# First group of a selective scan: weight scaling moved to ScalarE, all z pairs ahead of the first scan, GpSimd's products summed two slots late

## The chip, the cores and the metric

The kernel runs on one core of a Trainium2 chip. The metric is the device time of one execution in microseconds (us), as the median of several runs. The engines are TensorE (PE in the profile, its weight loads PEld), VectorE (DVE), ScalarE (ACT), GpSimd (POOL) and SyncE (SP), which issues the DMA transfers. Each engine works through its own queue in order and waits on semaphores that the others raise.

## What is computed

One block of a transformer-like net in float32: cross attention with quantised projections, a Mamba layer and a quantised gated FFN, each with a layer norm ahead and a residual behind. The Mamba layer is the one that the change is about (32 sequences of 64 tokens, model width 512, inner width 1024, 16 states):

```python
xn = x * rsqrt(mean(x * x) + EPS) * norm_w
x_inner, z = split(einsum('bld,ed->ble', xn, in_proj_w))
xc = silu(causal_conv4(x_inner, conv_w) + conv_b)
x_ssm = einsum('bld,ed->ble', xc, x_proj_w)          # 16 B, 16 C, 1 step size
dt = softplus(x_ssm[..., -1:] * dt_w + dt_b)
A = -exp(A_log)
# for each token t, h of 1024 x 16:
h = exp(dt_t * A) * h + (dt_t * u_t) * B_t           # u = xc
y_t = sum(h * C_t, axis=-1) + D_param * u_t
out = einsum('ble,de->bld', y * silu(z), out_proj_w) + residual
```

## The kernel before

Three stages follow one another, each a block at whose end the engines meet: attention (`xattn`), the Mamba layer (`mamba`) and the FFN. In attention a unit is 128 tokens; the last unit ends with a chain on VectorE: add a bias (L381), find the row maxima (L327), scale (L328, L329) and round and clip (L330 to L332); TensorE turns the result, ScalarE copies it to `ointT` (L469), TensorE projects it, and VectorE adds it to the residual `xres`. At that time the SP queue has already loaded `winT`, the input projection of the Mamba layer (L745), and GpSimd multiplies its four 128x2048 parts by the norm's weights (L269).

The Mamba layer works in eight groups of 256 tokens. Of each group the eight chunks of 128 inner channels are prepared and then scanned. Preparation of a group:

- two token halves are scaled by ScalarE (`yr`, L1109), turned by TensorE (L1263) and copied to `xnT` (L1122)
- four x pairs (two chunks each) are projected by TensorE (L1249), padded and begun by ScalarE (L1128, L1131), convolved by VectorE (L983), passed through tanh by ScalarE (L1137) and finished by VectorE to `uT` (L990)
- `uT` is projected to 33 rows (L1281); ScalarE copies them out (L1176) and SP writes them to memory and reads them back spread over the partitions: the step sizes as `dtrow` (L883), B and C as `bc` (L893)
- softplus of the step sizes, in two halves of four chunks: four ScalarE steps (L1153, L1156, L1158 with a table load, L1161) and an addition on VectorE (L996) give `dtT`
- four z pairs are projected by TensorE into the PSUM tile `psP`, passed through tanh by ScalarE (L1143) and finished by VectorE to `zs` (L974)
- two steps of ScalarE prepare the residual (L1115, `carry`)

The scan has 32 slots in a group, four for each chunk, with four of the 16 states in a slot. In slot s GpSimd makes the input (L917) in a ring of eight buffers `hs`; ScalarE makes the decays in the PSUM tile `psA`, two buffers, two slots ahead (L1095, L1099); VectorE scans (L1003); and the product with C is made by VectorE (L1011), in every second slot of four (s % 4 == 1) by GpSimd (L933). TensorE then adds the product to `psY` by a matmul with half the identity (L1227), and VectorE gates the finished chunk with z (L1018). While group g is scanned, group g + 1 is prepared, step by step at slots that lists fix (`XSLOT`, `ZSLOT`, `PSLOT`, `DSLOT`); the functions `prepare(g, s, p)` of the engines issue what stands in slot s. TensorE issues a slot's preparation ahead of its sum. GpSimd takes up the product of slot s behind its input of slot s + 4.

Group 0 has nothing to be prepared under. Its slots 0 to 31 of preparation run ahead of the first scan, with x pairs in the banks of `psA`. Its z pairs stand at the slots of `ZFIRST`: two ahead of the first scan, two at slots 0 and 2 of group 0's own scan, where the second half of its softplus also lies (`OFFSET`). Two lines couple them with the preparation of group 1: ScalarE copies a turned first half only when all z pairs of the group before are projected, and TensorE's queue holds the last z pair behind the sum of slot 1.

```python
act.wait_ge(zt_done, NP * g)              # turned(g, 0), L1120
pe.wait_ge(hc2_made, EC * g + k + 1)      # add_states, slot s % 4 == 1, L1223
pool.wait_ge(ns_done, SLOTS * g + s - RING + 1)   # drive(g, s), L916
```

Of the kernel before, what the change touches and what calls it, by code (L numbers as in the profile page):

```python
# [8 lines left out]
ALU = mybir.AluOpType  # L9
ACT = mybir.ActivationFunctionType  # L10
# [8 lines left out]
NS = 16  # L19
KC = 4  # L20
F = 2048
DC = D // P
# [62 lines left out]
def xattn(nc, io, c, xres, statsout, w):  # L85
# [6 lines left out]
    with ExitStack() as ctx:  # L92
# [120 lines left out]
        def _(pool):  # L213
# [53 lines left out]
            pool.wait_ge(w["win_in"], 16)  # L267
            for k in range(DC):
                ins = pool.tensor_scalar(w["win"][:, k, :], w["win"][:, k, :], w["vec"][:, k:k + 1], None, ALU.mult)  # L269
            ins.then_inc(w["win_scaled"], 1)  # L270

# [163 lines left out]
        def _(act):  # L435
# [88 lines left out]
            unit(U - 1, 1, after=False)  # L524
            ointT_out(U - 1)

# [172 lines left out]
TG = 2 * P  # L699
BG = TG // L  # L700
NG = NT // TG
EC = DI // P
NQ = 4
# [6 lines left out]
ZFIRST = [19, 21, SLOTS, SLOTS + 2]  # L710
# [10 lines left out]
BEHIND = 4  # L721
EARLY = 4
# [74 lines left out]
def mamba(nc, io, c, xres, statsin, statsout, w, w1_in):  # L797

    with ExitStack() as ctx:
# [56 lines left out]

        def turn(g, a):

            if a and type(g) is int and g == 0:
                return psP[:].rearrange("p n t -> p (n t)")  # L860
            return psO[:]
# [41 lines left out]
        def _(pool):  # L903
# [52 lines left out]
        def _(dve):  # L956
# [12 lines left out]
            def finish_z(g, j, p, first):  # L969

                dve.wait_ge(zth_made, NP * g + j + 1)
                if not first:
                    dve.wait_ge(out_done, 2 * (g - 1))
                dve.scalar_tensor_tensor(zs[p][:, PAIR * j:PAIR * j + PAIR, :], thz[:], 1.0, psP[:], ALU.add, ALU.mult).then_inc(zs_made, 1)  # L974
# [55 lines left out]
            def prepare(g, s, p):  # L1030

                first = type(g) is int and g < 2
                first0 = type(g) is int and g == 0
                if s - 2 in XSLOT:
                    convolve(g, XSLOT.index(s - 2))
                if s - 2 in (ZFIRST if first0 else ZSLOT):
                    finish_z(g, (ZFIRST if first0 else ZSLOT).index(s - 2), p, first)
# [26 lines left out]
            for s in range(SLOTS):  # L1064
                prepare(0, s, 0)
                complete(0, s, 0)
# [12 lines left out]
        def _(act):  # L1079
# [59 lines left out]
            def tanh_z(g, j, first):  # L1139
                act.wait_ge(zt_done, NP * g + j + 1)  # L1140
                if j or not first:
                    act.wait_ge(zs_made, NP * g + j)
                act.activation(thz[:], psP[:], ACT.Tanh, scale=0.5).then_inc(zth_made, 1)  # L1143
# [19 lines left out]

            def prepare(g, s, p):
# [9 lines left out]
                if s == PSLOT[1]:  # L1174
                    act.wait_ge(xp_done, g + 1)
                    act.copy(xss, psO[0:2 * NS + 1, 0:TG]).then_inc(xss_made, 1)  # L1176
                if s in (ZFIRST if first else ZSLOT):
                    tanh_z(g, (ZFIRST if first else ZSLOT).index(s), first)
# [21 lines left out]
            for s in range(SLOTS):  # L1200
                prepare(0, s, 0)
# [12 lines left out]
        def _(pe):  # L1214
            def add_states(g, s, p):

                k = s // 4
                if s % 4 == 0:
                    if not (type(g) is int and g == 0 and k < 2):
                        pe.wait_ge(gate_made, EC * g + k - 1)  # L1220
                    pe.matmul(psY[:, k % 2, 0:TG], diag[:, k, :], uT[p][:, k, :], start=True, stop=False)
# [4 lines left out]
                for n in range(NQ):  # L1226
                    ins = pe.matmul(psY[:, k % 2, 0:TG], half[:], hs[:, s % RING, n, :],  # L1227
                                    start=False, stop=(s % 4 == 3 and n == NQ - 1))
# [17 lines left out]
            def project_in(out, k):  # L1246
# [4 lines left out]
                return ins  # L1251

            def prepare(g, s, p):
# [31 lines left out]
                if s in (ZFIRST if first else ZSLOT):  # L1285
                    j = (ZFIRST if first else ZSLOT).index(s)
# [4 lines left out]
                    project_in(psP[:, 0, :], EC + PAIR * j)  # L1291
                    project_in(psP[:, 1, :], EC + PAIR * j + 1).then_inc(zt_done, 1)
# [582 lines left out]
```

## Time and profile before

| | |
|---|---|
| runs of the kernel before | 2249.04, 2255.59, 2257.16 us (median 2255.59) |
| profiled execution | 2259.54 us, of which the span from the first to the last instruction is 2257.8 |
| busy in the span | TensorE 83%, VectorE 76%, ScalarE 54%, GpSimd 49% |
| attention | from 0 to about 811 us |
| Mamba: preparation of group 0 | about 811 to 864.5 |
| Mamba: scans | 864.5 to about 1810 |
| FFN and its weights | about 1810 to 2258 |

Times in a timeline are us from the span's start. A row gives the start, the time taken, the engine, the line, the operation, what it writes and reads, how many such instructions were merged, and in brackets how long the engine had stood idle before and what ended that. A share of busy time says little over the whole span, since each stage has its own limit; it is read stage by stage.

### The profile page before, as it was taken

The page shows a single profiled execution, that of the slowest core. Times are in us where ns is not written, and L with a number is a line of the kernel's source. Part 1 is how long each engine was busy: PE and PEld are TensorE (multiplying, and loading weights), DVE is VectorE, ACT ScalarE, POOL GpSimd, SP SyncE. Part 2 cuts the span into 40 slices and gives each one's busy share as a digit, 9 for nine tenths or more (in the row PEclk, how much of TensorE's full clock was granted, in tenths as well). Part 3 has the DMA queues.
Part 4 walks back from the last instruction along what each step waited for, and adds up shares of the span by engine and source line. Part 5 has one row for each costly group of instructions (what it writes and reads, how often), then busy time and mean ns, then how long its engine had stood idle before and what let it go on. Part 6 is the DMA issues. An engine that isn't in the chain of part 4 may idle for free. (4 is left out here: it accounts for less than half of the span.)

```text
span 2257.8 us, 28329 instructions
## 1 busy us (share of the span) xinstructions
PE 1874.7 (83%) x8877; PEld 1437.7 (64%) x8910; DVE 1714.9 (76%) x2171; ACT 1211.5 (54%) x2613; POOL 1113.0 (49%) x573
## 2 busy tenths in 40 slices
PE   5889999899999755789898898989898864577777
PEld 4778888788878634567766676667766652234443
DVE  5555545545554554999999999999999995898885
ACT  2333333333334325685766758585766654666665
POOL 3221122212120326687777878777777971344442
PEclk9899999999999977999999999999999997798888
DMA  7000001000010102020100102020201204000000
GB/s 255 19 19 19 19 19 37 19 19 19 20 36 0 75 2 76 1 78 1 63 16 33 47 4 75 1 79 1 70 9 41 112 1 177 0 14 14 14 14 19
DMA packets 27422, 86.58 MB, mean 38 GB/s; under 512 B 4408, under 2 KB 5696, under 8 KB 23616
## 3 DMA queue, kind: packets, MB, share of 16 engines
q1 hardware_dynamic: 27328, 85.45, 10.6%
q8 instruction: 44, 0.72, 0.1%
q14 instruction: 50, 0.41, 0.1%
HBM read 80.98 MB, written 4.46 MB: 38 GB/s over the span
## 5 line engine op out<-in xcount | busy, mean ns | idle before, releaser
L1227 PE MATMUL psY<-hs,half_ident 128*128 128x256 f32 x2048 | 529.6, 408 | 135.8 <-POOL hs L933 74.9
L917 POOL TENSOR_TENSOR hs<-duT,bc 128x1024 f32<-128x1024 f32 x256 | 596.1, 2358 | 1.6 <-POOL duT L925 1.5
L1227 PEld LDWEIGHTS psY<-hs,half_ident 128*128 128x128 f32 x2048 | 408.1, 204 | 241.8 <-POOL hs L933 87.3
L1003 DVE TENSOR_TENSOR_SCAN psA<-psA,hs 128x1024 f32<-128x1024 f32 x192 | 439.5, 2289 | 38.5 <-ACT psA L1099 30.8
L1099 ACT ACTIVATE psA<-dtT,decay 128x252 f32<-128x252 f32 x1024 | 423.6, 460 | 0.2
L360 DVE TENSOR_REDUCE nmax<-psS 128x2 f32<-128x512 f32 x128 | 88.4, 691 | 273.8 <-PE psS L599 273.4
L477 ACT ACTIVATE prob<-psS,nmax 128x256 f32<-128x256 f32 x256 | 107.5, 471 | 311.5 <-DVE nmax L360 311.5
L933 POOL TENSOR_TENSOR hs<-hs,bc 128x1024 f32<-128x1024 f32 x64 | 156.6, 2446 | 191.9 <-DVE hs L1003 191.7
L1011 DVE TENSOR_TENSOR hs<-psA,bc 128x1024 f32<-128x1024 f32 x192 | 233.8, 1218 | 4.5
L242 POOL COPY qblk<-qT 32x512 f32<-32x512 f32 x64 | 38.8, 606 | 394.8 <-DVE qT L353 392.8
L1249 PE MATMUL psP<-xnT,winT 128*128 128x256 f32 x960 | 219.8, 382 | 5.3 <-DVE zs L974 5.1
L1249 PEld LDWEIGHTS psP<-xnT,winT 128*128 128x128 f32 x960 | 183.4, 192 | 36.1 <-issue 5.3
L627 PE MATMUL psO<-val,probT 128*128 128x66 f32 x1024 | 133.5, 275 | 40.3 <-DVE on L374 40.2
L1504 POOL TENSOR_TENSOR hg<-hh,g3B 128x512 f32<-128x512 f32 x64 | 95.0, 1485 | 145.6 <-DVE hh L1563 77.4
L1095 ACT COPY psA<-nil 128x16 f32<-128x16 f32 x256 | 44.1, 172 | 223.5 <-DVE hs L1011 213.8
L627 PEld LDWEIGHTS psO<-val,probT 128*128 128x128 f32 x1024 | 127.6, 196 | 43.8 <-DVE on L374 43.3
L1003 DVE TENSOR_TENSOR_SCAN hs<-psA,hs 128x1024 f32<-128x1024 f32 x64 | 145.9, 2280 | 0.0
L599 PE MATMUL psS<-kT,qblk 128*128 128x256 f32 x512 | 145.1, 408 | 0.0
L220 POOL CAST ctx_hi<-ctx_raw 128x2048 fp32r<-128x2048 f32 x16 | 32.8, 2049 | 192.9 <-DMA ctx_raw<-in_ctxT 192.9
L1241 PE MATMUL psO<-woutT,zs 128*128 128x512 f32 x256 | 117.2, 593 | 1.4 <-DVE xres L1025 0.9
L1751 PE MATMUL psG<-w0b,aT 128*128 128x512 bf16 x241 | 71.0, 408 | 50.2 <-DVE hh L1563 46.1
L586 PE MATMUL psK<-ctx_hi,wkv_hi 128*128 128x512 f32 x256 | 91.2, 483 | 15.9 <-DVE wkv_lo L281 15.9
(229 smaller groups left out, 3324.7 us busy)
## 6 DMA issues: line engine op xcount, KB each, us to landing
bc<-ssm_rows SPq DMA_DIRECT2D x64, 512.0 KB, 3.8
ctx_raw<-in_ctxT SPq DMA_DIRECT2D x16, 1024.0 KB, 4.8
w_raw<-in_w SPq DMA_DIRECT2D x2, 4096.0 KB, 18.1
xres<-in_x SPq DMA_DIRECT2D x4, 1024.0 KB, 14.6
winT<-in_win SPq DMA_DIRECT2D x1, 4096.0 KB, 12.4
winT<-in_w SPq DMA_DIRECT2D x1, 4096.0 KB, 14.8
out_x<-out_row SPq DMA_DIRECT2D x16, 256.0 KB, 2.0
wkv_raw<-in_wkvT SPq DMA_DIRECT2D x2, 1024.0 KB, 10.2
```

What stands on the lines that cost most here:

```text
L477: ins = act.activation(prob[:, i % 2, j, :], psS[:, i % 2, j * LC:(j + 1) * LC], ACT.Exp, bias=nmax[:, i % 2, j:j + 1])
L599: ins = pe.matmul(psS[:, i % 2, j * LC:(j + 1) * LC], qblk[p][:, k, b, 2 * j:2 * j + 2, :].rearrange("p h t -> p (h t)"), kT[p][:, k, b * ...
L627: ins = pe.matmul(o_pairs[:, q // DC, q % DC, :], probT[:, i % 2, 2 * j + m, :], val[p][:, 2 * b + m, 2 * q:2 * q + 2, :].rearrange("p h e ...
L917: pool.tensor_tensor(hs[:, s % RING], duT[:, s // 4, :].unsqueeze(1).to_broadcast([P, NQ, TG]), bc[:, 0, q * NQ:(q + 1) * NQ, :], ALU.mult ...
L933: pool.tensor_tensor(h, h, bc[:, 1, POOLQ * NQ:(POOLQ + 1) * NQ, :], ALU.mult).then_inc(hc2_made, 1)
L1003: dve.tensor_tensor_scan(b if s % 4 == POOLQ else a, a, b, 0.0, ALU.mult, ALU.add).then_inc(scan_made, 1)
L1011: dve.tensor_tensor(hs[:, s % RING], psA[:, s % 2].rearrange("p n b t -> p n (b t)"), bc[:, 1, q * NQ:(q + 1) * NQ, :], ALU.mult).then_inc ...
L1099: ins = act.activation(psA[:, s % 2, n, :, 1:L], d, ACT.Exp, scale=decay[:, k, m:m + 1])
L1227: ins = pe.matmul(psY[:, k % 2, 0:TG], half[:], hs[:, s % RING, n, :], start=False, stop=(s % 4 == 3 and n == NQ - 1))
L1241: ins = pe.matmul(psO[:], zs[p][:, k, a * P:(a + 1) * P], w["wout"][:, k, :], start=(k == 0), stop=(k == EC - 1))
L1249: ins = pe.matmul(out, w["win"][:, m, k * P:(k + 1) * P], xnT[:, m, :], start=(m == 0), stop=(m == DC - 1))
L1504: pool.tensor_tensor(hg[:, r], hh[:, s % 2, :], g3B[:, r], ALU.mult).then_inc(hg_made, 1)
```

## The change

Scaling of `winT` leaves GpSimd. ScalarE does it at the end of attention, in four passes, two ahead of its last copy of attention (`ointT_out`) and two behind it.

Group 0's preparation is written out on VectorE, ScalarE and TensorE, in place of the slots. All four z pairs stand ahead of the first scan. For that the second and third go to banks of `psA` that x pairs 0 and 1 have left (`zbank`), and `ZFIRST` is gone. The two residual steps of ScalarE stand behind the tanh of x pairs 1 and 2.

In all groups TensorE sums in another order. The diagonal term of a chunk opens it at its first slot (`begin_states`); slot 0's product is summed at slot 0, none at slot 1, slot 2's at slot 2, and those of slots 1 and 3 at slot 3, behind the preparation of that slot. GpSimd's wait for a free ring buffer counts by that order (`SUMMED`).

```diff
@@ GpSimd, end of attention
-            pool.wait_ge(w["win_in"], 16)
-            for k in range(DC):
-                ins = pool.tensor_scalar(w["win"][:, k, :], w["win"][:, k, :], w["vec"][:, k:k + 1], None, ALU.mult)
-            ins.then_inc(w["win_scaled"], 1)
@@ ScalarE, end of attention
+            def scale_win(k):
+                act.activation(w["win"][:, k, :], w["win"][:, k, :], ACT.Copy, scale=w["vec"][:, k:k + 1]).then_inc(w["win_scaled"], 1)
+
+            act.wait_ge(w["in"], 64)
+            act.wait_ge(w["win_in"], 16)
+            scale_win(0)
+            scale_win(1)
             ointT_out(U - 1)
+            scale_win(2)
+            scale_win(3)
@@ tables
-ZFIRST = [19, 21, SLOTS, SLOTS + 2]
+SUMS = [[4 * (s // 4) + r for r in ([0], [], [2], [1, 3])[s % 4]] for s in range(SLOTS)]
+SUMMED = [r for late in SUMS for r in late]
+        def zbank(g, j):
+            if type(g) is int and g == 0 and j in (1, 2):
+                return bank(0, j - 1)
+            return psP[:]
@@ GpSimd, drive
-                    pool.wait_ge(ns_done, SLOTS * g + s - RING + 1)
+                    f, r = (g, s - RING) if s >= RING else (g - 1, s - RING + SLOTS)
+                    pool.wait_ge(ns_done, SLOTS * f + SUMMED.index(r) + 1)
@@ VectorE, ahead of group(0, 0)
-            for s in range(SLOTS):
-                prepare(0, s, 0)
-                complete(0, s, 0)
+            for j in range(NP):
+                convolve(0, j)
+                finish_u(0, j, 0)
+                if j == 2:
+                    finish_z(0, 0, 0, True)
+            for j in range(1, NP - 1):
+                finish_z(0, j, 0, True)
+            softplus(0, 0)
+            finish_z(0, NP - 1, 0, True)
@@ ScalarE, ahead of the first decays
-            for s in range(SLOTS):
-                prepare(0, s, 0)
+            for a in range(2):
+                turned(0, a, True)
+            for j in range(NP):
+                pad(0, j)
+                tanh_x(0, j)
+                if j == 2:
+                    tanh_z(0, 0, True)
+                if 0 < j < NP - 1:
+                    carry(0, j - 1)
+            tanh_z(0, 1, True)
+            rows_out(0)
+            soften(0, 0, 0)
+            soften(0, 0, 1)
+            tanh_z(0, 2, True)
+            soften(0, 0, 2)
+            soften(0, 0, 3)
+            tanh_z(0, 3, True)
@@ TensorE, group
-                    if type(g) is int and g == 0:
-                        prepare(g, s + SLOTS, p)
                     if after:
                         prepare(g + 1, s, 1 - p)
-                    add_states(g, s, p)
+                    if s % 4 == 0:
+                        begin_states(g, s // 4, p)
+                    for r in SUMS[s]:
+                        add_states(g, r)
@@ TensorE, ahead of group(0, 0)
-            for s in range(SLOTS):
+            for s in range(XSLOT[-1] + 1):
                 if s == XSLOT[0]:
-                    pe.wait_ge(w["win_scaled"], 1)
+                    pe.wait_ge(w["win_scaled"], DC)
                 prepare(0, s, 0)
+            pe.wait_ge(xnT_made, 2)
+            project_z(0, 0)
+            pe.wait_ge(u_made, 1)
+            project_z(0, 1)
+            for s in PSLOT:
+                prepare(0, s, 0)
+            project_z(0, 2)
+            pe.wait_ge(zs_made, 1)
+            project_z(0, 3)
```

What this makes of the queues. ScalarE before, from the last x pair's tanh to the first scan's decays of group 0 (`thx` is the x tanh, `thz` the z tanh, `yr` here the 33 rows, `log1p` and `dtT` softplus):

```order
L1137 ACTIVATE thx<-psA 128x512
L1176 COPY yr<-psO 33x256
L1143 ACTIVATE thz<-psP 128x512 x2
L1153 ACTIVATE log1p<-dtrow,vec 128x256 x4
L1156 ACTIVATE log1p<-log1p 128x1024
L1158 ACT_TABLE_LOAD
L1158 ACTIVATE log1p<-log1p 128x1024
L1161 ACTIVATE dtT<-dtrow,vec 128x256 x4
L1095 COPY psA<-nil 128x16
L1099 ACT_TABLE_LOAD
```

Both z tanh of this stretch stand between the 33 rows and softplus; two more follow in the scan. The same stretch of ScalarE in the changed kernel:

```order
L1156 ACTIVATE thx<-psA 128x512
L1162 ACTIVATE thz<-psA 128x512
L1185 COPY yr<-psO 33x256
L1172 ACTIVATE log1p<-dtrow,vec 128x256 x4
L1175 ACTIVATE log1p<-log1p 128x1024
L1162 ACTIVATE thz<-psA 128x512
L1177 ACT_TABLE_LOAD
L1177 ACTIVATE log1p<-log1p 128x1024
L1180 ACTIVATE dtT<-dtrow,vec 128x256 x4
L1162 ACT_TABLE_LOAD
L1162 ACTIVATE thz<-psP 128x512
L1114 COPY psA<-nil 128x16
```

The second z tanh has moved ahead of the rows, the third into softplus and the fourth behind it. TensorE before, at the first two chunks of group 0's scan (`psY` from `diag_skip` opens a chunk, `psY` from `hs` is a sum of four matmuls, `psP` from `xnT` a z or x pair, `psO` from `yr` a turned half of group 1):

```order
L1221 MATMUL psY<-uT,diag_skip 128x256
L1227 MATMUL psY<-hs,half_ident 128x256 x4
L1263 MATMUL psO<-ident,yr 128x128 x4
L1227 MATMUL psY<-hs,half_ident 128x256 x4
L1249 MATMUL psP<-xnT,winT 128x256 x8
L1263 MATMUL psO<-ident,yr 128x128 x4
L1227 MATMUL psY<-hs,half_ident 128x256 x4
L1249 MATMUL psP<-xnT,winT 128x256 x8
L1227 MATMUL psY<-hs,half_ident 128x256 x4
L1221 MATMUL psY<-uT,diag_skip 128x256
L1227 MATMUL psY<-hs,half_ident 128x256 x12
```

The first of the two `psP` rows is the last z pair of group 0, the second x pair 0 of group 1. The same place of TensorE in the changed kernel:

```order
L1256 MATMUL psY<-uT,diag_skip 128x256
L1266 MATMUL psY<-hs,half_ident 128x256 x4
L1307 MATMUL psO<-ident,yr 128x128 x8
L1266 MATMUL psY<-hs,half_ident 128x256 x4
L1288 MATMUL psP<-xnT,winT 128x256 x8
L1266 MATMUL psY<-hs,half_ident 128x256 x8
L1256 MATMUL psY<-uT,diag_skip 128x256
L1266 MATMUL psY<-hs,half_ident 128x256 x8
```

The z pair is gone, and the sum of slot 1 has moved from ahead of slot 2 to behind the x pair, beside that of slot 3.

## Rows read from the trace of the kernel before

**Rows 1.** Stretches: us; PE, PEld, DVE, ACT, POOL busy (count); PEclk; DMA; GB/s.

```profile
864.50:908.00 43.50, 27.56 (x98) 21.62 (x98) 26.09 (x22) 26.11 (x58) 31.19 (x14) 0.74 0.00 1
908.00:1790.00 882.00, 777.61 (x3150) 601.65 (x3151) 848.65 (x708) 609.51 (x1476) 691.46 (x302) 0.96 0.12 40
```

**Rows 2.** Timeline, end of attention: start, us, engine, line, operation, [idle before <-releaser].

```profile
778.95 0.59 ACT L486 COPY probT<-psT 128x512 f32<-128x512 f32 x1 [1.56 <-PE psT L611]
...
781.88 22.00 POOL L269 TENSOR_SCALAR winT<-winT,vec 128x2048 f32<-128x2048 f32 x4
...
783.09 3.04 DVE L381 TENSOR_TENSOR on<-on,bvB 128x512 f32<-128x512 f32 x1
...
798.62 5.54 DVE L332 TENSOR_SCALAR oint<-on 128x512 bf16<-128x512 f32 x1
...
804.93 0.59 ACT L469 COPY ointT<-psM 128x512 bf16<-128x512 bf16 x1 [25.39 <-PE psM L635]
...
810.83 1.52 ACT L1109 ACTIVATE yr<-xres,mv_mamba,ln_small 128x512 f32<-128x512 f32 x2 [5.31 <-PEq L92]
```

**Rows 3.** Timeline of DVE, first and last normalising instruction of an ordinary unit.

```profile
680.66 0.69 DVE L381 TENSOR_TENSOR on<-on,bvB 128x512 f32<-128x512 f32 x1
...
683.48 0.43 DVE L332 TENSOR_SCALAR oint<-on 128x512 bf16<-128x512 f32 x1
```

**Rows 4.** Groups of ACT by line: busy us, mean ns; idle before.

```profile
L440 ACT CAST wkv_hi<-wkv_raw 128x2048 fp32r<-128x2048 f32 x2 | 3.8, 1900 | 6.4 <-DMA wkv_raw<-in_wkvT 6.4
```

**Rows 5.** The load of winT: its issue in the timeline; KB and us to landing.

```profile
756.77 0.39 SPq L745 DMA_DIRECT2D winT<-in_win  x1
...
winT<-in_win SPq DMA_DIRECT2D x1, 4096.0 KB, 12.4
```

**Rows 6.** Timeline, preparation of group 0: a residual step, the issue for dtrow.

```profile
826.86 0.81 ACT L1115 ACTIVATE xres<-xres,ln_small 128x512 f32<-128x512 f32 x1
...
844.67 0.34 SPq L883 DMA_DIRECT2D dtrow<-ssm_rows  x1
```

**Rows 7.** The tile dtrow from 800 to 870 us, its transfer.

```profile
DMA to landing us min/median/max: 4.3/4.3/4.3
```

**Rows 8.** Timeline: second z tanh, softplus, first scan.

```profile
851.43 0.60 ACT L1143 ACTIVATE thz<-psP 128x512 f32<-128x512 f32 x1 [4.53 <-PE psP L1249]
851.93 2.06 ACT L1153 ACTIVATE log1p<-dtrow,vec 128x256 f32<-128x256 f32 x4
...
864.54 2.30 DVE L1003 TENSOR_TENSOR_SCAN psA<-psA,hs 128x1024 f32<-128x1024 f32 x1 [3.87 <-POOL hs L917]
```

**Rows 9.** Timeline, scan of group 0.

```profile
872.47 0.67 DVE L974 SCALAR_TENSOR_TENSOR zs<-thz,psP 128x512 f32<-128x512 f32 x1
...
879.54 3.78 PE L1227 MATMUL psY<-hs,half_ident 128*128 128x256 f32 x8 [6.68 <-POOL hs L933]
...
887.21 0.59 ACT L1122 COPY xnT<-psO 128x512 f32<-128x512 f32 x1 [13.04 <-issue]
...
889.49 2.30 DVE L1003 TENSOR_TENSOR_SCAN psA<-psA,hs 128x1024 f32<-128x1024 f32 x1 [11.68 <-ACT psA L1099]
...
907.45 0.69 DVE L990 SCALAR_TENSOR_TENSOR uT<-thx,psP 128x512 f32<-128x512 f32 x1 [3.20 <-ACT thx L1137]
```

**Rows 10.** Timeline of DVE, first and last of five scans with such waits.

```profile
967.66 2.30 DVE L1003 TENSOR_TENSOR_SCAN psA<-psA,hs 128x1024 f32<-128x1024 f32 x1 [0.92 <-ACT psA L1099]
...
1725.31 2.30 DVE L1003 TENSOR_TENSOR_SCAN psA<-psA,hs 128x1024 f32<-128x1024 f32 x1 [0.95 <-ACT psA L1099]
```

**Rows 11.** Timelines of PE and of ACT ahead of such a wait (1093.82).

```profile
1078.69 3.55 PE L1227 MATMUL psY<-hs,half_ident 128*128 128x256 f32 x8 [2.62 <-POOL hs L933]
...
1091.54 0.60 ACT L1143 ACTIVATE thz<-psP 128x512 f32<-128x512 f32 x1 [2.92 <-PE psP L1249]
```

**Rows 12.** A stretch within that sum, columns as in Rows 1.

```profile
1078.80:1079.60 0.80, 0.80 (x2) 0.71 (x3) 0.80 (x2) 0.60 (x1) 0.80 (x1) 0.50 0.00 0
```

**Rows 13.** Timeline, convolution of x pair 0 under the scan of group 3.

```profile
1279.33 2.71 DVE L983 SCALAR_TENSOR_TENSOR psP<-xpad,vec,psP 128x256 f32<-128x256 f32 x6 [1.38 <-ACT psP L1131]
```

More of the change, by code:

```diff
@@ L973, in finish_z @@
                     dve.wait_ge(out_done, 2 * (g - 1))
-                dve.scalar_tensor_tensor(zs[p][:, PAIR * j:PAIR * j + PAIR, :], thz[:], 1.0, psP[:], ALU.add, ALU.mult).then_inc(zs_made, 1)
+                dve.scalar_tensor_tensor(zs[p][:, PAIR * j:PAIR * j + PAIR, :], thz[:], 1.0, zbank(g, j), ALU.add, ALU.mult).then_inc(zs_made, 1)
             def convolve(g, j):
@@ L1035, in prepare @@
                     convolve(g, XSLOT.index(s - 2))
-                if s - 2 in (ZFIRST if first0 else ZSLOT):
-                    finish_z(g, (ZFIRST if first0 else ZSLOT).index(s - 2), p, first)
+                if s - 2 in ZSLOT and not first0:
+                    finish_z(g, ZSLOT.index(s - 2), p, first)
                 if s == SSLOT[0]:
@@ L1142, in tanh_z @@
                     act.wait_ge(zs_made, NP * g + j)
-                act.activation(thz[:], psP[:], ACT.Tanh, scale=0.5).then_inc(zth_made, 1)
+                act.activation(thz[:], zbank(g, j), ACT.Tanh, scale=0.5).then_inc(zth_made, 1)
             def soften(g, half, part):
@@ L1162, in soften, with rows_out @@
                     ins.then_inc(soft_made, 1)
+            def rows_out(g):
+                act.wait_ge(xp_done, g + 1)
+                act.copy(xss, psO[0:2 * NS + 1, 0:TG]).then_inc(xss_made, 1)
             def prepare(g, s, p):
@@ L1174, in prepare @@
                 if s == PSLOT[1]:
[L1175 to L1178, printed above, removed]
+                    rows_out(g)
+                if s in ZSLOT:
+                    tanh_z(g, ZSLOT.index(s), first)
                 for half in range(2):
@@ L1214, in _, with begin_states, add_states @@
         def _(pe):
-            def add_states(g, s, p):
+            def begin_states(g, k, p):
+                if not (type(g) is int and g == 0 and k < 2):
+                    pe.wait_ge(gate_made, EC * g + k - 1)
+                pe.matmul(psY[:, k % 2, 0:TG], diag[:, k, :], uT[p][:, k, :], start=True, stop=False)
+            def add_states(g, s):
                 k = s // 4
[L1218 to L1221, printed above, removed]
                 if s % 4 == POOLQ:
@@ L1227, in add_states @@
                     ins = pe.matmul(psY[:, k % 2, 0:TG], half[:], hs[:, s % RING, n, :],
-                                    start=False, stop=(s % 4 == 3 and n == NQ - 1))
+                                    start=False, stop=(SUMMED.index(s) % 4 == 3 and n == NQ - 1))
                 ins.then_inc(ns_done, 1)
@@ L1251, in project_in, with project_z @@
                 return ins
+            def project_z(g, j):
+                project_in(zbank(g, j)[:, 0, :], EC + PAIR * j)
+                project_in(zbank(g, j)[:, 1, :], EC + PAIR * j + 1).then_inc(zt_done, 1)
             def prepare(g, s, p):
@@ L1284, in prepare @@
                         ins.then_inc(xp_done, 1)
-                if s in (ZFIRST if first else ZSLOT):
-                    j = (ZFIRST if first else ZSLOT).index(s)
+                if s in ZSLOT and not first:
+                    j = ZSLOT.index(s)
                     if j == 0:
@@ L1290, in prepare @@
                         pe.wait_ge(zs_made, NP * g + j)
-                    project_in(psP[:, 0, :], EC + PAIR * j)
-                    project_in(psP[:, 1, :], EC + PAIR * j + 1).then_inc(zt_done, 1)
+                    project_z(g, j)
             def group(g, p, before=True, after=True):
```

## The prediction

> **What bounds the kernel now.** I read the stages first, then the places where VectorE (DVE) stands still, then what it stands still for. In the long scan stretch VectorE is busy 848.65 of 882 us [rows 1]: there it is the bound, and only work taken off VectorE, or a wait of VectorE, can shorten it. In the 43.5 us after the first scan it is busy only 26.09 [rows 1], so that stretch is bound by waits. The third place is the end of attention, where VectorE looks busy but its instructions are several times their usual length [rows 2, 3]. The change touches all three, and between the last two lies the preparation of the first group. The FFN behind the scans is not touched.
>
> **Part 1, weight scaling from GpSimd to ScalarE.** GpSimd's four products over winT run from 781.88 for 22.00 us. Beside them VectorE's normalisation of the last unit runs from 783.09 (L381) to 804.16 (end of L332): 21.07 us, with 3.04 us for L381 and 5.54 us for L332 [rows 2]. In an ordinary unit the same seven instructions run from 680.66 to 683.91, 3.25 us, with 0.69 and 0.43 us for these two [rows 3]. The slow ones are as long as one product of GpSimd (22.00 / 4 = 5.5 us), so they wait for it. All that follows hangs on L332: turning, ointT, projection, residual, the next stage. With GpSimd idle there, 21.07 - 3.25 = **-17.8 us**.
>
> ScalarE now pays for the scaling. A ScalarE pass over 128x2048 from SBUF to SBUF takes 1.90 us [rows 4]; the new one has the same shape, so 4 x 1.90 = 7.6 us. ScalarE's last piece of attention ends at 778.95 + 0.59 = 779.5 [rows 2], and winT landed at 756.77 + 12.4 = 769.2 [rows 5], so nothing holds it: two passes run to 783.4, ahead of ointT, which now comes at 804.93 - 17.8 = 787.1; two more run to 787.7 + 3.8 = 791.5, ahead of ScalarE's next instruction at 810.83 - 17.8 = 793.0 [rows 2]. Cost on the path: nothing, with 1.5 us to spare. Had the passes twice this length, the last two would end at 795.3 and cost 2.3 us.
>
> **Part 2, the preparation of group 0.** The x pairs still go round ScalarE and VectorE one after the other, but ScalarE's two residual steps (L1115, 0.81 us [rows 6]) and the first z tanh (0.60 [rows 8]) now stand directly between pairs. Before, one L1115 lay beside a convolution and one between pairs. So one 0.81 and one 0.60 more are on the path: +1.4, and the row of step sizes, dtrow, starts and lands 1.4 later. It landed at 844.67 + 4.3 = 849.0 [rows 6, 7], yet softplus (L1153) began only at 851.93, straight behind the second z tanh (851.43) [rows 8]. That tanh now comes ahead of the wait for dtrow, so softplus begins at 849.0 + 1.4 = 850.4, with one more tanh (0.60) inside its chain: -1.5 + 0.6 = -0.9. The matmuls of the two further z pairs run while ScalarE waits for dtrow and in softplus; the fourth tanh (and a table load that is only moved) comes behind softplus, while VectorE and GpSimd make the first scan's input. Net **-0.9 us** for the first scan, 864.54 before [rows 8]. If dtrow in truth landed as late as 851.93, it is +2.0; if all three moved steps are hidden, -3.0 + 0.6 = -2.4.
>
> **Part 3, the stall in group 0.** VectorE waits 11.68 us for the fifth scan's decays at 889.49; ScalarE stands idle 13.04 us until 887.21, at the copy of the next group's first turned half (L1122) [rows 9]. By the code that copy waits for all four z pairs of group 0. The last stands on TensorE behind the sum of GpSimd's product, and TensorE waits 6.68 us for that, until 879.54 [rows 9]. After the change nothing in group 0 waits on its own z pairs: the copy follows the transposes, done well before. So 11.68 goes, and with it two finishing steps of z on VectorE (0.67 each [rows 9]), which now lie under the preparation: 11.7 + 1.3 = **-13.0 us**. What is late next is x pair 0 of group 1: after the stall ScalarE's two table loads and softplus still make VectorE wait 3.20 us at 907.45 [rows 9], and I leave that in place. If these waits grow by as much as 3 us, the term is -10.
>
> **Part 4, GpSimd's products summed two slots late.** The four sums of a chunk are done in the order 0, 2, 1, 3, the last two at slot 3 behind that slot's projection. The wait for GpSimd leaves the head of TensorE's queue. In the loop this matters where TensorE feeds ScalarE and that feeds VectorE. The place is the first z pair of the next group: TensorE waits 2.62 us for GpSimd, its sum then takes 3.55 us [rows 11], the z pair comes late, ScalarE waits 2.92 for it at 1091.54 [rows 11], and VectorE 0.96 for decays. Five such waits, 0.92 to 0.96 us, the first at 967.66 and the last at 1725.31 [rows 10], are 4.7 us. The other waits before a scan have ScalarE busy with table loads and softplus, and stay. So **-4.7 us**; at worst 0 of it. On GpSimd, the ring of eight product buffers is freed later for every fourth buffer; GpSimd then waits with its next products queued behind, but these are needed some six scans later. I take 0.
>
> There is a price on the other side. With the odd sum gone from the middle, TensorE's idle time in a chunk lies in one piece, just ahead of sum 2 and the projection behind it. In the sum after the 2.62 us gap the granted clock was 0.50, that is 1.2 instead of 2.4 GHz [rows 12]. When such a stretch met x pair 0 of a group, VectorE waited 1.38 us for it at 1279.33, once in the seven groups [rows 13]. I take no more than that once, since the sums and output projections keep TensorE occupied in the later chunks; up to seven times it would be 7 x 1.4 = 9.8 us.
>
> On this the Trainium skill, page "TensorE: Matmul & The Clock Gate", section "HAM oscillation", speaks against the change: matmuls that come in bursts with waits between them start each burst on the slow clock, and joining the bursts is the cure. By that rule every joined gap is paid, which makes the loop's term +9.8 - 4.7 = +5.1 instead of -4.7 and the whole -26.6. The trace agrees that a gap can do this, at 1078.69.
>
> **The sum.** -17.8 - 0.9 - 13.0 - 4.7 = -36.4 us on the profiled execution's 2259.54, that is 2223.1. This execution lies 3.95 above the median of the three runs, 2255.59; against the median the forecast is 2219.2.
>
> **Rivals.**
> (a) *Slow clock at each group's first x pair.* The joined gap precedes x pair 0 in all seven groups: +9.8, and the 4.7 may not come back either. For: [rows 13], the same place, and the rule above. Against: six of the seven groups show no such wait. Time: 2219.2 + 9.8 = 2229, or 2234 without the 4.7.
> (b) *Group 0 finds another stall.* ScalarE carries softplus, two table loads, turned copies and decays in the first eight slots; if that chain or x pair 0 gives back half of 13.0, the time is 2226.
> (c) *GpSimd is not what slows VectorE at the end of attention*, so the scaling's move does nothing: 2219.2 + 17.8 = 2237. Against: GpSimd's product length in VectorE's rows [rows 2, 3].
> (d) *Slower.* The half-clock sums become the rule in the scan loop: each of 7 x 8 = 56 chunks loses half of 3.55, 1.8 us, on TensorE [rows 11, 12], ahead of a projection. Passed on to VectorE in full that is 99 us, 2318; it turns the gain into a loss once 36.4 / 99 = 37% of it reaches VectorE. For: each chunk gets one longer gap. Against: TensorE is busy 777.61 of 882 us [rows 1], so some 100 us of its time absorb such losses, and VectorE rarely waits for it now. With half of it the time is 2219 + 50 = 2269.
>
> **How the numbers follow.** Forecast 0.70, (a) 0.13, (b) 0.08, (c) 0.04, (d) 0.05. The range: below, the preparation at -2.4 and the runs' own spread (the fastest of before is 6.5 under the median) give about 2211; above, (a) without the loop's gain, 2234, and (c), 2237, with some spread, 2240. That holds all but (d), mixtures and surprises. A measurement of this kernel can tell about 0.5%, 11 us, from no change. Only (d) stands on the other side: faster 0.94, same 0.03, slower 0.03 (part of (d) lies within 0.5%).
>
> **What would show it.** Right: at the end of attention L381 to L332 take about 3.3 us and ScalarE's four passes some 1.9 each; softplus of the first half begins as soon as dtrow lands; no VectorE wait over 4 us between the first scan and the eighth, and that stretch shrinks from 43.5 to about 30.5; the 0.96 waits are gone. Wrong: VectorE waiting for the x pairs' copies in many groups, TensorE's granted clock in the scan stretch well under its 0.96 [rows 1], GpSimd idle for TensorE's sums with scans waiting on it, or ointT late behind the scaling.

## The result and the profile after

The changed kernel takes 2224.87 us (median of five executions, 2220.3 to 2225.62) against 2255.59 before (also five): a ratio of 0.987, 95% interval 0.9851 to 0.9889, so it is faster by about 31 us. The forecast was 2219, with a range from 2211 to 2240. The profiled execution after took 2225.62 us, with a span of 2223.8.

The five stages are cut at the same instructions in every trace: ScalarE's normalisation with which Mamba begins ([rows 2], the last row), the first scan [rows 8], the eighth scan of group 0 (it stands straight behind the last row of [rows 9]), the last group's first residual sum on VectorE, and the end of the span.

| us | before | after | difference | forecast |
|---|---|---|---|---|
| up to the normalisation | 810.83 | 793.34 | -17.49 | -17.8 |
| to the first scan | 53.71 | 51.91 | -1.80 | -0.9 |
| first to eighth scan | 43.51 | 29.77 | -13.74 | -13.0 |
| eighth scan to the last group's residual | 882.90 | 880.77 | -2.13 | -4.7 |
| rest, mostly FFN | 466.85 | 468.01 | +1.16 | 0 |
| span | 2257.8 | 2223.8 | -34.0 | -36.4 |

VectorE's chain at the end of attention began 0.34 us later in the trace after (783.43 instead of 783.09), so that end itself gained 17.83. The FFN's instructions are the same in both kernels; the rest took 465.1 to 468.1 us in the traces below, so its +1.16 is taken for no effect of the change. The fourth row has such a spread too: in the four kernels below that sum in slot order there, as the kernel before does, that stretch took 879.7 to 882.5 us.

The end of attention after, timeline of VectorE and ScalarE (start, us, engine, line, operation, idle before and what ended it). It answers to [rows 2] and [rows 3]:

```profile
783.43 0.69 DVE L376 TENSOR_TENSOR on<-on,bvB 128x512 f32<-128x512 f32 x1
...
786.25 0.43 DVE L327 TENSOR_SCALAR oint<-on 128x512 bf16<-128x512 f32 x1
```

```profile
779.77 3.89 ACT L522 ACTIVATE winT<-winT,vec 128x2048 f32<-128x2048 f32 x2
787.44 0.58 ACT L464 COPY ointT<-psM 128x512 bf16<-128x512 bf16 x1 [3.78 <-PE psM L640]
787.93 3.89 ACT L522 ACTIVATE winT<-winT,vec 128x2048 f32<-128x2048 f32 x2
793.34 0.81 ACT L1128 ACTIVATE yr<-xres,mv_mamba,ln_small 128x512 f32<-128x512 f32 x1 [1.52 <-PEq L92]
```

The same two VectorE instructions take 0.69 and 0.43 us again, and the seven from the first to the last 3.25, as in any other unit. ScalarE's four passes take 1.95 us each; two end 3.78 us ahead of the turned copy and two lie behind it, and 1.52 us are left over before the next stage.

The preparation: ScalarE's softplus, the transfer that it waits for (KB and us to landing), then VectorE's first scan. It answers to [rows 7, 8]:

```profile
831.99 2.07 ACT L1172 ACTIVATE log1p<-dtrow,vec 128x256 f32<-128x256 f32 x4 [4.59 <-DMA dtrow<-ssm_rows]
```

```profile
dtrow<-ssm_rows SPq DMA_DIRECT2D x1, 128.0 KB, 2.9
```

```profile
845.25 2.30 DVE L1016 TENSOR_TENSOR_SCAN psA<-psA,hs 128x1024 f32<-128x1024 f32 x1 [2.51 <-POOL hs L930]
```

Softplus now starts when the step sizes (`dtrow`) land, not behind a z tanh.

Group 0, VectorE's waits between the first and the eighth scan, before the one for x pair 0, then after; they answer to [rows 9]:

```profile
897.89 2.71 DVE L983 SCALAR_TENSOR_TENSOR psP<-xpad,vec,psP 128x256 f32<-128x256 f32 x6 [2.20 <-ACT psP L1131]
```

```profile
864.86 2.71 DVE L996 SCALAR_TENSOR_TENSOR psP<-xpad,vec,psP 128x256 f32<-128x256 f32 x6 [1.07 <-ACT psP L1150]
...
874.41 0.69 DVE L1003 SCALAR_TENSOR_TENSOR uT<-thx,psP 128x512 f32<-128x512 f32 x1 [3.20 <-ACT thx L1156]
```

The wait of 11.68 us is gone. The 3.20 stayed, and the wait for x pair 0 fell from 2.20 to 1.07.

The stretches (us; PE, PEld, DVE, ACT, POOL busy; PEclk; DMA; GB/s), against [rows 1]:

```profile
845.20:875.00 29.80, 19.71 (x74) 15.67 (x74) 25.06 (x20) 24.31 (x54) 29.80 (x14) 0.81 0.00 0
875.00:1755.00 880.00, 771.58 (x3152) 599.09 (x3153) 849.27 (x708) 609.94 (x1476) 693.32 (x303) 0.96 0.12 40
```

VectorE is as busy as before in the loop; the stretch of group 0 lost its idle time (43.50 - 26.09 = 17.4 us before, 4.7 after).

Waits of VectorE by cause from the eighth scan to the residual (engine, line, waited for: us in total, times, longest). Before, then after:

```profile
DVE psA L1003 <- ACT psA L1099: 19.1, 17, 1.7
...
DVE psP L983 <- ACT psP L1131: 1.6, 2, 1.4
```

```profile
DVE psA L1016 <- ACT psA L1118: 14.5, 13, 1.7
DVE psP L996 <- ACT psP L1150: 3.8, 10, 0.8
```

Between these two traces waiting for decays fell by 4.6 us, as forecast; waiting for the convolutions' x pairs rose by 2.2, to 10 waits of 0.2 to 0.8 us.

### The profile page after: what moved, and what is told of

Read it like the earlier page. It is cut to its first block and busy times, and to the rows that moved or that the text cites. A ratio compares the mean times of both kernels' runs of the same rounds, so it can differ in the third digit from the quotient of the medians.

```text
span 2223.8 us, 28329 instructions
## 1 busy us (share of the span) xinstructions
PE 1864.2 (84%) x8877; PEld 1435.2 (65%) x8910; DVE 1697.9 (76%) x2171; ACT 1218.1 (55%) x2617; POOL 1091.1 (49%) x569
## 5 line engine op out<-in xcount | busy, mean ns | idle before, releaser
L1266 PE MATMUL psY<-hs,half_ident 128*128 128x256 f32 x2048 | 509.7, 400 | 113.7 <-DVE hs L1024 113.7
L1266 PEld LDWEIGHTS psY<-hs,half_ident 128*128 128x128 f32 x2048 | 402.2, 199 | 205.3 <-DVE hs L1024 143.1
```

## Experiments

One theory and its rivals stood at the start. The theory is the prediction: GpSimd's scaling slows VectorE by contention, z pairs inside the scan make the 11.68 us stall, and the late sums are worth the 0.96 us waits of the loop. The rivals: the scaling is something VectorE's chain waits for; the sum of GpSimd's product, not the z pairs, makes the stall; the late sums give back in slow matmuls what they save.

**The weight scaling alone** (kernel before, one edit):

```diff
-            for k in range(DC):
-                ins = pool.tensor_scalar(w["win"][:, k, :], w["win"][:, k, :], w["vec"][:, k:k + 1], None, ALU.mult)
...
+            scale_win(0)
+            scale_win(1)
             ointT_out(U - 1)
+            scale_win(2)
+            scale_win(3)
```

> The kernel before with one part of the change: winT is scaled by ScalarE (two passes ahead of its last copy of attention, two behind). Theory (GpSimd's products hold up VectorE's normalisation): L381 to L332 of the last unit take 3.3 us instead of 21.1, the stage behind starts 17.5 us earlier, all later stretches keep their lengths (53.7 us to the first scan, 11.7 us stall in group 0): about 2238 us. Rival (VectorE is slow there for another reason): no change, about 2255 us; rival (ScalarE's passes come late): 2 to 4 us less gain, about 2241.

Measured: 2243.1 us against 2257.18 for the kernel before on the same chip, ratio 0.9942 (0.992 to 0.9965). In its trace Mamba begins at 792.75, 18.1 earlier than before, and the stall in group 0 is untouched:

```profile
871.87 2.30 DVE L1008 TENSOR_TENSOR_SCAN psA<-psA,hs 128x1024 f32<-128x1024 f32 x1 [11.84 <-ACT psA L1104]
```

The part stands by itself. Its median gained only 14.1, four less than its trace.

**The written-out preparation alone** (kernel before; all four z pairs ahead of the first scan; scaling on GpSimd, sums in slot order):

```diff
-ZFIRST = [19, 21, SLOTS, SLOTS + 2]
...
-            for s in range(SLOTS):
-                prepare(0, s, 0)
-                complete(0, s, 0)
+            for j in range(NP):
+                convolve(0, j)
+                finish_u(0, j, 0)
+                if j == 2:
+                    finish_z(0, 0, 0, True)
...
```

> The kernel before with the written-out preparation of group 0 alone (all z pairs ahead of the first scan); scaling stays on GpSimd and TensorE sums in slot order. Theory now: taking the z pairs out is not enough, since the sum of slot 1 still stands at the head of TensorE's queue, ahead of the second turned half and of x pair 0 of group 1; the stretch from the first scan to the eighth is about 37.5 us (43.5 before, 29.8 in the changed kernel), the first scan 1.8 us earlier: about 2248 us. Rival (the z pairs alone are the stall, as the prediction's third part has it): that stretch is about 30 us, about 2240.

Measured: 2248.99 us, ratio 0.9965 (0.9946 to 0.9983). First to eighth scan takes 37.43 us, as expected: 6.1 of the 13.7. A stall of 5.68 us stays. Timelines of TensorE, ScalarE and VectorE there (the first row of the first two is the first turned half, the last row the second):

```profile
866.27 0.68 PE L1301 MATMUL psO<-ident,yr 128*128 128x128 f32 x4
874.02 3.78 PE L1260 MATMUL psY<-hs,half_ident 128*128 128x256 f32 x8 [7.08 <-POOL hs L940]
877.60 1.06 PE L1301 MATMUL psO<-ident,yr 128*128 128x128 f32 x4
```

```profile
868.67 0.59 ACT L1135 COPY xnT<-psO 128x512 f32<-128x512 f32 x1
...
878.75 0.59 ACT L1135 COPY xnT<-psO 128x512 f32<-128x512 f32 x1 [6.86 <-PE psO L1301]
```

```profile
881.03 2.29 DVE L1010 TENSOR_TENSOR_SCAN hs<-psA,hs 128x1024 f32<-128x1024 f32 x1 [5.68 <-ACT psA L1112]
```

With no z pair left, the first half is turned early and copied without a wait. But the sum of GpSimd's product still stands at the head of TensorE's queue, 7.08 us, and the transposes of the next group's second half behind it. ScalarE's second turned copy waits for these, and the decays for ScalarE. So the z pairs lengthened the stall but did not make it alone.

This trace also shows the end of attention a second way, timeline of VectorE with GpSimd's scaling beside it:

```profile
782.93 3.05 DVE L380 TENSOR_TENSOR on<-on,bvB 128x512 f32<-128x512 f32 x1
...
787.12 0.49 DVE L329 TENSOR_SCALAR on<-on,iso 128x512 f32<-128x512 f32 x1
787.64 5.47 DVE L330 TENSOR_SCALAR on<-on 128x512 f32<-128x512 f32 x1
793.14 5.54 DVE L331 TENSOR_SCALAR oint<-on 128x512 bf16<-128x512 f32 x1
```

Here the instruction at 787.12 got through between two products of GpSimd, and the chain took 15.75 us instead of 21.07. The trace of the next kernel has 15.74. That is 5.3 us by how VectorE's instructions fall between GpSimd's. It would explain why the scaling alone gains less in the medians than in the traces, but only the profiled executions show which size they had. The spread of the times does not settle it: the kernels with GpSimd products there spread over 6.3 to 15.0 us in 5 to 20 executions a chip, the others over 2.7 to 8.4 in 4 or 5, and more executions spread further anyway.

**The late sums alone** (kernel before):

```diff
+SUMS = [[4 * (s // 4) + r for r in ([0], [], [2], [1, 3])[s % 4]] for s in range(SLOTS)]
...
-                    add_states(g, s, p)
+                    for r in SUMS[s]:
+                        add_states(g, r)
```

> The kernel before with late sums alone: order 0, 2, 1, 3 in a chunk; z pairs of group 0 where they were, scaling on GpSimd. Theory: the last z pair of group 0 no longer stands behind GpSimd's product, so the 11.7 us stall shrinks to some 2 us; the scan loop gains about 2 us as in the changed kernel: about 2244 us. Rival (late sums matter in the loop alone): the stall stays, about 2253 us. Rival (they cost more than they bring, by the slow clock): above 2256.

Measured: 2246.91 us, ratio 0.9953 (0.9935 to 0.9971). First to eighth scan takes 33.75, so late sums alone take 9.8 of the 13.7, and the wait of 11.68 is 1.92:

```profile
876.78 2.30 DVE L1006 TENSOR_TENSOR_SCAN psA<-psA,hs 128x1024 f32<-128x1024 f32 x1 [1.92 <-ACT psA L1102]
```

In the loop it is 1.1 us shorter (881.78): VectorE's waits for decays fall to 14.7 us and those for x pairs rise to 4.7, with 0.55 to 0.60 us at x pair 0 of each of the six loop groups.

**The change without the late sums**:

```diff
-SUMS = [[4 * (s // 4) + r for r in ([0], [], [2], [1, 3])[s % 4]] for s in range(SLOTS)]
+SUMS = [[s] for s in range(SLOTS)]
```

> The changed kernel with the sums put back into slot order (0, 1, 2, 3), the rest as changed. Theory: 8 us come back in group 0 (first to eighth scan about 37.5 us) and 2 us in the loop, with the 0.96 us waits for decays back: about 2235 us. Rival (late sums are worth only the loop's 2 us): about 2227 us.

Measured: 2232.39 us, ratio 0.9889 (0.9861 to 0.9918), about halfway between theory and rival; the trace decides. First to eighth scan takes 37.22, with the same chain as in the kernel with the preparation alone; VectorE's wait:

```profile
869.03 2.29 DVE L1016 TENSOR_TENSOR_SCAN hs<-psA,hs 128x1024 f32<-128x1024 f32 x1 [5.67 <-ACT psA L1118]
```

The two parts of the gain in group 0 therefore overlap: z pairs 6.1 alone, late sums 9.8 alone, 13.7 together. The loop takes 879.67, no longer than with late sums (880.77). The expectation that the loop would lose without them fell.

The loop's length can be read in ten traces that differ in it only by the order of sums. In slot order it takes 882.90 (before), 882.54 (scaling alone), 880.03 (preparation alone), 879.67 (here) and 880.98 (next kernel); in late order 881.78 (late sums alone), 880.77 and 880.38 (the change, twice), 880.17 and 880.60 (the two experiments behind the next). The two sets overlap. What parts the ten is the written-out preparation: the three without it take 881.78 to 882.90, the seven with it 879.67 to 880.98. So, as far as one trace of each can show it, the loop's 2.1 us go with the preparation; by which path is open.

**Late sums only in the first chunk of group 0** (the change otherwise):

```diff
+LATE = [[0], [], [2], [1, 3]]
+def sums(g, s):
+    return LATE[s] if type(g) is int and g == 0 and s < 4 else [s]
...
-                    for r in SUMS[s]:
+                    for r in sums(g, s):
```

> The changed kernel with late sums in the first chunk of group 0 alone; all other chunks sum in slot order. Theory now (late sums pay in group 0's first chunk and come to nothing in the loop): first to eighth scan about 29.8 us as in the changed kernel, the loop within 1 us of it: about 2225 us. Rival (the loop's waits were worth 4.7 us, as the prediction had it): about 2229 us; rival (late sums cost in the loop): about 2222 us.

Measured: 2225.47 us, ratio 0.9866 (0.9843 to 0.989), the same as the whole change. First to eighth scan 29.72, loop 880.98. As far as these times can tell, the late order pays in one of all 64 chunks. Three of the 0.96 us waits are back (four in all, and one in the changed kernel); the first, on VectorE:

```profile
937.08 2.30 DVE L1025 TENSOR_TENSOR_SCAN psA<-psA,hs 128x1024 f32<-128x1024 f32 x1 [0.96 <-ACT psA L1127]
```

and the x pairs' waits fall from 3.8 to 1.9 us. The late order trades one for the other.

**GpSimd busy at the end of attention, with nothing waiting for it** (the change, and in addition four useless products over tiles that attention no longer needs):

```diff
+            pool.wait_ge(kv_done, U * BLK)
+            for t in (ctx_hi[0], ctx_hi[1], ctx_lo[0], ctx_lo[1]):
+                pool.tensor_scalar(t.bitcast(F32R), t, 0.5, None, ALU.mult)
```

> The changed kernel with four products of 128x2048 put on GpSimd at the place where the scaling of winT stood, over tiles that nobody reads any more and that nobody waits for; they add work to GpSimd and leave nothing out. Theory (VectorE loses to GpSimd as a neighbour, not to the scaling as something waited for): VectorE's normalisation of the last unit takes 15.7 or 21.1 us again instead of 3.2, and the next stage starts 12 to 18 us later: 2237 to 2243 us. Rival (the scaling was waited for, or took something else with it): no change, 2225.

Measured: 2241.92 us, ratio 0.9942 (0.9922 to 0.9962), and 16.5 us above the kernel of the last experiment, which ran on the same chip; Mamba begins at 810.11 instead of 793.34. Timelines of GpSimd and of VectorE:

```profile
781.48 10.69 POOL L269 TENSOR_SCALAR ctx_hi<-ctx_hi 128x2048 fp32r<-128x2048 f32 x2
792.14 11.02 POOL L269 TENSOR_SCALAR ctx_lo<-ctx_lo 128x2048 fp32r<-128x2048 f32 x2
```

```profile
782.69 2.96 DVE L379 TENSOR_TENSOR on<-on,bvB 128x512 f32<-128x512 f32 x1
785.69 0.69 DVE L325 TENSOR_REDUCE omax<-on 128x1 f32<-128x512 f32 x1
...
786.79 5.66 DVE L328 TENSOR_SCALAR on<-on,iso 128x512 f32<-128x512 f32 x1
792.49 5.46 DVE L329 TENSOR_SCALAR on<-on 128x512 f32<-128x512 f32 x1
797.98 5.46 DVE L330 TENSOR_SCALAR oint<-on 128x512 bf16<-128x512 f32 x1
```

No engine reads these products, and yet VectorE's three scalings take 5.46 to 5.66 us, as long as one product (10.69 / 2 = 5.35), and the whole chain 20.75. So it is contention, not a wait for the scaled weights. The reduction keeps its 0.69 us.

The Trainium skill, page "SBUF — State Buffer", section "SBUF: two separate sides", says that VectorE and GpSimd share one pair of ports, taken as a lock for a whole instruction by whichever comes first, and that a VectorE instruction is subject to it in its two-port modes or, against a GpSimd instruction that reads SBUF, with two SBUF inputs, while TensorE and ScalarE never are. The trace agrees: whole products are waited for, the reduction is not, and ScalarE's passes leave VectorE at 0.43 us.

**All four passes behind the turned copy** (the change, order on ScalarE):

```diff
+            ointT_out(U - 1)
             scale_win(0)
             scale_win(1)
-            ointT_out(U - 1)
```

> The changed kernel with all four scaling passes behind ScalarE's last copy of attention. Theory (two passes lie in idle time ahead of that copy, two just fit behind it with 1.5 us to spare): the last pass ends about 2.4 us after the point where the next stage began, and that stage begins 2.4 us later; about 2227 us. Rival (the next stage does not wait for the passes): no change in the trace.

Measured: 2228.14 us in its one execution, so this is read from the trace alone. Timeline of ScalarE:

```profile
789.38 0.59 ACT L464 COPY ointT<-psM 128x512 bf16<-128x512 bf16 x1 [7.65 <-PE psM L640]
789.86 7.68 ACT L522 ACTIVATE winT<-winT,vec 128x2048 f32<-128x2048 f32 x4
797.83 1.52 ACT L1128 ACTIVATE yr<-xres,mv_mamba,ln_small 128x512 f32<-128x512 f32 x2 [0.29 <-PEq L92]
```

From the turned copy to the next stage 8.45 us instead of 5.90: 2.55 on the path, 2.4 expected. So the place ahead of the copy hides two passes, and the place behind it has room for two and not for four.

**Filler matmuls ahead of x pair 0** (the change, and in addition six matmuls at slot 1 into unused columns of a PSUM bank):

```diff
+FILL = 6
...
+                    if s == 1 and after:
+                        for n in range(FILL):
+                            pe.matmul(psY[:, 0, TG:2 * TG], half[:], uT[p][:, 0, :], start=False, stop=False)
```

> The changed kernel with six further 256-column matmuls on TensorE in slot 1 of every group that prepares another, into columns of a bank that nobody reads: extra work of some 2.8 us in the gap of 4 us ahead of the second turned half. Theory (x pair 0 is late because the sum of slot 2 and the pair itself run at the half clock behind that gap): the granted clock stays at 1.00 there, the sum of slot 2 takes 1.9 instead of 3.8 us, and VectorE's waits for x pair 0 (0.3 to 0.8 us, five of them, 2.9 us in all) go: about 2222 us. Rival (x pair 0 waits for ScalarE's copy of the second half): the waits stay, about 2225, or above if the extra matmuls come in the way.

Measured: 2219.7 us, ratio 0.9843 (0.982 to 0.9866). TensorE at the start of group 4's scan, the kernel after first, then with the fillers, and last with the fillers at the start of group 6's scan:

```profile
1358.19 0.81 PE L1307 MATMUL psO<-ident,yr 128*128 128x128 f32 x4 [3.99 <-ACT xnT L1141]
1359.67 3.78 PE L1266 MATMUL psY<-hs,half_ident 128*128 128x256 f32 x8 [0.67 <-DVE hs L1024]
1363.24 4.65 PE L1288 MATMUL psP<-xnT,winT 128*128 128x256 f32 x16
```

```profile
1353.75 2.76 PE L1348 MATMUL psY<-uT,half_ident 128*128 128x256 f32 x12
1357.91 0.63 PE L1308 MATMUL psO<-ident,yr 128*128 128x128 f32 x4 [1.40 <-ACT xnT L1142]
1359.39 3.54 PE L1267 MATMUL psY<-hs,half_ident 128*128 128x256 f32 x8 [0.85 <-DVE hs L1025]
1362.77 3.62 PE L1289 MATMUL psP<-xnT,winT 128*128 128x256 f32 x16
```

```profile
1609.87 1.99 PE L1267 MATMUL psY<-hs,half_ident 128*128 128x256 f32 x8 [0.85 <-DVE hs L1025]
1612.17 3.72 PE L1289 MATMUL psP<-xnT,winT 128*128 128x256 f32 x16 [0.32 <-ACT xnT L1142]
```

(A row counts each of these matmuls as two: the six fillers are x12.) The granted clock in group 4, after, then with the fillers, each for the sum and then for x pair 0 (after: its first part; columns as above):

```profile
1359.70:1363.20 3.50, 3.50 (x8) 2.83 (x9) 3.40 (x3) 2.25 (x7) 3.50 (x2) 0.50 0.00 0
1363.30:1365.20 1.90, 1.90 (x6) 1.54 (x5) 1.90 (x1) 1.65 (x5) 0.04 (x1) 0.50 0.00 0
```

```profile
1359.40:1362.70 3.30, 3.30 (x8) 2.67 (x9) 3.19 (x2) 2.25 (x6) 3.30 (x2) 0.52 0.00 0
1362.80:1366.20 3.40, 3.40 (x17) 3.01 (x16) 3.37 (x3) 1.77 (x5) 0.28 (x1) 1.00 0.00 0
```

In the kernel after, TensorE idles 3.99 and 0.67 us with four transposes between, the sum behind runs at 0.50 (1.2 of 2.4 GHz), and x pair 0 begins at 0.50 and takes 4.65 us. With the fillers x pair 0 runs at the full clock, 3.62 to 3.72 us in all groups. The sum ahead of it takes the expected 1.9 to 2.0 us in five of the seven groups that prepare another, as in group 6; in groups 1 and 4 it stays slow (3.68 and 3.54), and VectorE does not wait for x pair 0 there. So the pair at full clock is enough. VectorE's waits for x pairs fall from 3.8 us to

```profile
DVE psP L997 <- ACT psP L1151: 0.9, 2, 0.5
```

and the loop takes 876.62 instead of 880.77; 2.9 of these 4.2 us are the waits for x pairs. In group 0's scan the wait for x pair 0 falls from 1.07 to 0.42.

The three last kernels ran on one chip: the change again, the change with these fillers again, and with eight fillers at slot 1 and two more at slot 2 (`FILL = [8, 2]`).

> The changed kernel as it is, for a comparison on the same chip with the two that follow: about 2225 us, ratio 0.987.

> The changed kernel with six extra matmuls in slot 1, again, beside the changed kernel on the same chip. Theory (the waits for x pair 0 are worth 3 to 4 us): 3 to 5 us below it, about 2220.5 us. Rival (the first comparison was across chips): within 1 us of it.

> The changed kernel with eight extra matmuls in slot 1 and two in slot 2, behind the second turned half. Theory (what matters is that x pair 0 runs at the full clock; the sum of slot 2 has time to spare): no further gain, within 1 us of the one with six, about 2220.5 us. Rival (the sum at the half clock still costs): 1 to 2 us below; rival (the extra matmuls come in the way of the sum): 1 to 2 us above.

Measured against the kernel before at 2256.52: the change 2225.84 (ratio 0.9874, 0.9859 to 0.989), with six fillers 2220.3 (0.9845, 0.9832 to 0.9859), with ten 2219.68 (0.9852, 0.9834 to 0.9869). The 5.5 us of the six fillers showed again, and here no executions overlap (2218.16 to 2220.85 with them, 2224.99 to 2227.75 without). The kernel with six beats both the kernel before and the changed one. With ten, the median is no better. That does not test what a fast sum is worth, for in this second trace with six the sum took 1.89 to 1.99 us in all seven groups already. Nor is it excluded that the four further matmuls come in the way: with ten, the trace has 30.33 us from the first to the eighth scan instead of 29.12 and a loop of 878.03 instead of 876.4; VectorE waits 1.63 us for x pair 0 in the one instead of 0.42, and 2.0 us for x pairs in the other instead of 0.6.

## Why the prediction was right, and where its steps were off

The total held because the two large terms, parts 1 and 3, had the right size. Part 2 gave 0.9 us more than forecast and part 4 2.6 less.

- **Part 1, the scaling (-17.8).** Right in place, cause and size: 17.83 in the traces, the passes at 1.95 us instead of 1.90, with 1.52 us to spare where 1.5 was forecast. What failed is the step from the profiled execution to the median. The forecast took the full 17.8 off both, but 21.07 us was the longer of two sizes of the hold, and in medians the part alone is worth 14.1. The profiled execution lay 3.95 above its median before and 0.75 after; these 3.2 us are the larger part of the 5.7 between forecast and measured median. The two sizes fit this and are not shown to be all of it; GpSimd's useless products cost 16.5 in medians.
- **Part 2, the preparation (-0.9).** It came to -1.80. The chain ahead of the row of step sizes grew by 1.86 (1.4 forecast), softplus no longer waits past the landing (2.91, as forecast by [rows 7, 8]), the stretch from softplus to the first scan grew by 0.65 (0.6 forecast), and the landing took 2.9 us instead of 4.3, which nobody forecast: +1.86 - 2.91 + 0.65 - 1.4 = -1.80. With a landing of 4.3 us the same preparation, alone in the kernel before, gained nothing (53.66 us). Why the landing differs stays open: 4.0 to 4.3 us in the kernel before and with one part of the change alone, 2.9 to 3.5 wherever ScalarE's scaling and the written-out preparation come together, GpSimd's useless products or not.
- **Part 3, the stall (-13.0).** The size was right (-13.74), the reason half wrong. The step "after the change nothing in group 0 waits on its own z pairs: the copy follows the transposes, done well before" credited the z pairs with all of it. That holds for the first turned half; the second half's transposes were not done well before, for they too stand behind the sum of slot 1, which the step left out. The z pairs alone give 6.1, and without the late sums 7.5 of the 13.7 are lost. In the whole change both parts are there, so the mistake did not show in the total. The 3.20 us wait stayed as forecast. The step overlooked that VectorE waited 2.20 us for x pair 0 in group 0 too; this fell to 1.07, which is more than the 0.7 us that the term gave beyond its forecast.
- **Part 4, the late sums in the loop (-4.7).** Mis-sized: -2.1 in the trace, and by the kernels with sums in slot order (879.67 and 880.98) none of that can be put down to them; it goes with the written-out preparation, on a path that the forecast did not have and that stays open. The five waits of 0.92 to 0.96 us went as the step says (a sixth of that size, which it did not count, stays in every trace), and TensorE's 55.4 us of waiting for GpSimd's products went too, while its waits for VectorE's rose from 41.1 to 80.5. But the price that the step took once, 1.38 us [rows 13], was paid in smaller pieces and more often: 0.2 to 0.8 us at x pair 0 in four of the loop's six groups, and 2.2 us more in all waits for x pairs.
- **Rivals.** Rival (a) is the one that came in, in part: the joined gap ahead of x pair 0 is there, with the half clock in it, at no more than 0.8 us a group in the loop and not 1.4. The rule weighed in the prediction (the Trainium skill, page "TensorE: Matmul & The Clock Gate", section "HAM oscillation": a burst behind a gap starts slow, and joining the bursts is the cure) pointed the right way. The trace agrees in kind, and the fillers show a cure of this sort at work, 4.65 to 3.62 us; but the 9.8 us that it would have made of the seven groups was three times too much: VectorE's waits at x pair 0 come to 3.3 us (1.07 in group 0's scan, 2.2 in the loop), and to 3.6 before (2.20 and 1.38). Rival (b) did not come in: group 0 has no new stall. Rival (c) is refuted by the scaling alone and by the useless products. Of (d) nothing is seen: the granted clock of the loop is 0.96 as before. Sums slowed to over 3 us were even fewer, 10 instead of 19 in the loop; what counts is whether x pair 0 behind them is slow too.

## What to carry to other kernels

An engine whose instructions are suddenly as long as its neighbour's may be held by it, which useless work on the neighbour can show: move the neighbour's work to an engine that does not compete, into a gap shown in the timeline, and expect the hold's size to vary between executions. A stall of one engine behind a queue of another can have every instruction of that queue as a cause: ask what still stands at its head once the named one is gone. And where an order is changed everywhere for the sake of one place, try it at that place alone, since elsewhere it may only trade one wait for another.

## What the hardware showed that was not expected

- GpSimd's hold on VectorE came in two sizes for the same instructions, 21.07 us in one trace and 15.75 in two, by whether one of them got in between two products.
- Useless matmuls gave 5.5 us. The projection behind them ran at the full clock in all groups (4.65 to 3.62 us in group 4), even where the sum between stayed slow (3.54).
- The same 128 KB transfer took 2.9 to 4.3 us to land, by the kernel around it; why is open.
- GpSimd's waits changed their cause, from VectorE's scans (172.8 us) to TensorE's late sums, and VectorE waited for GpSimd nowhere in the loop:

```profile
POOL hs L930 <- PE psY L1266: 158.0, 41, 7.1
```
